# One column group per key tile: values times all four query tiles at once, partial sums added by a stack of identities

## The diff under test

The product with the values is made with all four query tiles at once: one matmul of 512 columns for each key tile, in the column group `kt % 4` of the array. The four column groups so hold partial sums, each of two key tiles, for all 512 queries. ScalarE copies 128x512 instead of 128x128. Instead of one transpose, four matmuls take 128 columns of the copy each as weights and multiply them with a stack of four 32x32 identities, which transposes them and adds the four partial sums.

```diff
     VW = 32
+    PARTS = P // VW
...
-        pv_sb = sb("pv_sb", [P, P])
+        pv_sb = sb("pv_sb", [P, GT * P])
+        stack = sb("stack", [P, VW])
...
                     for kt in range(part * 2, part * 2 + 2):
-                        for j in range(GT):
-                            ins = nc.tensor.matmul(pv_ps[j * VW:(j + 1) * VW, 0:P], v_head[slot][:, kt, :],
-                                                   probs_t[slot][:, kt, j * P:(j + 1) * P], start=kt == 0, stop=kt == KT - 1)
+                        c = kt % PARTS
+                        ins = nc.tensor.matmul(pv_ps[c * VW:(c + 1) * VW, :], v_head[slot][:, kt, :], probs_t[slot][:, kt, :],
+                                               start=kt < PARTS, stop=kt >= KT - PARTS)
...
                 def transpose_back(g):
-                    nc.tensor.transpose(back_ps[:, 0:P], pv_sb[:, :], ident[:, :]).then_inc(back_done, 1)
+                    for j in range(GT):
+                        ins = nc.tensor.matmul(back_ps[:, j * VW:(j + 1) * VW], pv_sb[:, j * P:(j + 1) * P], stack[:, :], start=True, stop=True)
+                    ins.then_inc(back_done, 1)
...
                 def copy_products(g):
                     act.wait_ge(pv_done, g + 1)
-                    nc.scalar.activation(pv_sb[:, :], pv_ps[:, 0:P], ACT.Copy).then_inc(pv_copied, 1)
+                    nc.scalar.activation(pv_sb[:, :], pv_ps[:, :], ACT.Copy).then_inc(pv_copied, 1)
...
+        "stack": np.tile(np.eye(32, dtype=np.float32), (P // 32, 1)),
```

More of the change, by code:

```diff
@@ L613, in _ @@
                 sp.dma_start(ident[:, :], io["ident"]).then_inc(ident_in, 16)
+                sp.dma_start(stack[:, :], io["stack"]).then_inc(ident_in, 16)
                 for t in range(ZSLOTS):
@@ L717, in head @@
                         transpose_probs(h, t, back=g - 2 if t % GT == 2 and not first else None)
-                pe.wait_ge(ident_in, 16)
+                pe.wait_ge(ident_in, 32)
                 scores_of(0, 0, 0)
@@ L1489 @@
         "sfc2_t": np.asarray(L0_ffn_sfc2).T, "sfc3_t": np.asarray(L0_ffn_sfc3).T,
-        "ident": np.eye(P, dtype=np.float32), "below": np.triu(np.ones((P, P)), 1).astype(ml_dtypes.bfloat16),
+        "ident": np.eye(P, dtype=np.float32), "stack": np.tile(np.eye(32, dtype=np.float32), (P // 32, 1)), "below": np.triu(np.ones((P, P)), 1).astype(ml_dtypes.bfloat16),
         "ones": np.ones((P, P), ml_dtypes.bfloat16),
```

## The program it belongs to

```python
# x: (8, 1024, 256) float32; 16 heads of width 16; 128 (batch, head) pairs
def attn(h):                                   # h = layernorm(x)
    q, k, v = (h @ W.T + b for each of q, k, v)          # (B, S, 16, 16)
    scores = einsum('bqhd,bkhd->bhqk', q, k) / 4
    pos_emb = dist_emb[MAX_POS - 1 + distance]
    scores += einsum('bqhd,qkd->bhqk', q, pos_emb)
    scores += einsum('bkhd,qkd->bhqk', k, pos_emb)
    probs = softmax(scores)
    return einsum('bhqk,bkhd->bqhd', probs, v)           # the change is here
x = x + attn(layernorm(x))
x = x + shared_ffn(layernorm(x)) + top2_of_16_experts(layernorm(x))
```

## Where the time went without the edit

| | before |
|---|---|
| median time | 5390.81 us |
| profiled execution, its own time | 5389.06 us |
| its span | 5387.4 us |
| busy TensorE matmul / weight load | 4632.2 us (86%) / 3650.2 us (68%) |
| busy VectorE / ScalarE / GpSimd | 3696.0 (69%) / 3176.3 (59%) / 363.1 (7%) us |
| share of the DMA engines' time in the stretch 2200 to 4650 us | 0.97, at 257 GB/s |
| granted TensorE clock in that stretch (1 is full speed) | 0.98 |

### Profiler output for the unedited kernel

How to read it: one execution, slowest core, us unless ns; L and a number is a source line. 1 busy time by engine, 2 the same in 40 slices (tenths; PEclk the granted TensorE clock), 3 DMA queues, 4 the chain that set the end, 5 groups by cost and what they waited for, 6 DMA issues and landing times. The chain is left out here.

```text
span 5387.4 us, 135398 instructions
## 1 busy us (share of the span) xinstructions
PE 4632.2 (86%) x47104; PEld 3650.2 (68%) x47104; DVE 3696.0 (69%) x6135; ACT 3176.3 (59%) x3984; POOL 363.1 (7%) x563
## 2 busy tenths in 40 slices
PE   6758888888898899899999999999999995887874
PEld 4448888888898899566666666666666663555553
DVE  4437776766676677788888888888888872444433
ACT  3446665665565666677777777777777771232221
POOL 0000000000000000000000000000000000223343
PEclk9868888888887888999999999999999997999987
DMA  8999999999999999999999999999999997234445
GB/s 198 226 254 373 360 367 362 354 375 357 356 376 359 357 368 362 254 265 271 266 267 262 261 264 261 263 267 264 268 251 267 261 236 251 98 114 160 138 161 179
DMA packets 1647273, 1475.36 MB, mean 274 GB/s; under 512 B 290640, under 2 KB 1467344, under 8 KB 1639056
## 3 DMA queue, kind: packets, MB, share of 16 engines
q1 hardware_dynamic: 1633744, 1432.32, 88.1%
q0 software_dynamic: 13440, 41.96, 2.3%
HBM read 793.44 MB, written 680.26 MB: 274 GB/s over the span
## 5 line engine op out<-in xcount | busy, mean ns | idle before, releaser
L533 DVE TENSOR_TENSOR z<-q_ps,units 128x1024 f32<-128x1024 f32 x1024 | 1246.4, 1224 | 608.1 <-PE q_ps L466 408.0
L508 ACT ACTIVATE units<-k_ps 128x1024 f32<-128x1024 f32 x1040 | 1093.7, 1059 | 764.6 <-PE k_ps L475 588.2
L787 DVE CUSTOM_DVE_ANT_0 scores<-qk_ps,a_z 128x1024 f32<-128x1024 f32 x1024 | 1251.9, 1223 | 356.8 <-DMA a_z<-z_all 241.2
L746 ACT ACTIVATE probs<-scores,minus_max 128x1024 f32<-128x1024 f32 x1024 | 1173.5, 1146 | 87.6 <-DVE minus_max L787 85.6
L686 PE MATMUL pt_ps<-a_ident,probs 128*128 128x128 f32 x8192 | 1104.2, 278 | 39.7 <-DVE probs_t L795 35.7
L475 PE MATMUL k_ps<-rising,keys 96*128 96x128 bf16 x8320 | 965.5, 272 | 145.9 <-DMA keys<-k_tiles_all 101.6
L466 PE MATMUL q_ps<-falling,queries 96*128 96x128 bf16 x8192 | 953.2, 272 | 114.9 <-DVE z L533 114.9
L686 PEld LDWEIGHTS pt_ps<-a_ident,probs 128*128 128x128 f32 x8192 | 893.9, 141 | 206.7 <-DVE probs_t L795 106.9
L475 PEld LDWEIGHTS k_ps<-rising,keys 96*128 96x128 bf16 x8320 | 877.8, 192 | 155.3 <-issue 105.7
L466 PEld LDWEIGHTS q_ps<-falling,queries 96*128 96x128 bf16 x8192 | 864.4, 193 | 125.3 <-DVE z L533 125.2
L753 ACT ACTIVATE probs_t<-pt_ps 128x512 f32<-128x512 f32 x1024 | 609.1, 595 | 339.8 <-PE pt_ps L686 339.7
(11 more groups left out here) (108 smaller groups left out, 2715.5 us busy)
## 6 DMA issues: line engine op xcount, KB each, us to landing
z_all<-z SPq DMA_DIRECT2D x1024, 512.0 KB, 9.0
a_z<-z_all SPq DMA_DIRECT2D x1024, 512.0 KB, 5.3
keys<-k_tiles_all SPq DMA_DIRECT2D x348, 256.0 KB, 8.1
queries<-q_tiles_all SPq DMA_DIRECT2D x96, 256.0 KB, 10.3
q_rows<-q_rows_all SPq DMA_DIRECT2D x768, 32.0 KB, 3.5
k_rows<-k_rows_all SPq DMA_DIRECT2D x768, 32.0 KB, 3.4
slots<-zeros SPq DMA_DIRECT2D x4, 6144.0 KB, 40.1
rows<-slots SPq DMA_DIRECT2D x48, 512.0 KB, 4.0
```

Of the source, the lines that this page charges most:

```text
L508: nc.scalar.activation(to, k_ps[step % 2].rearrange("p a c -> p (a c)").rearrange("p (k r q) -> p r q k", q=QS, r=STEPS), ACT.Copy).then_i ...
L533: nc.vector.tensor_tensor(z[step % SLOTS].rearrange("p q (c k) -> p q c k", k=QS), q_ps[step % 2].rearrange("p a (q c k) -> p (a q) c k", ...
L746: nc.scalar.activation(probs[t % 2][:, :], scores[t % GT][:, :], ACT.Exp, scale=-1.0, bias=minus_max[:, t % GT:t % GT + 1]).then_inc(exp_d ...
L787: nc.vector.tensor_tensor_reduce(out=scores[t % GT][:, :], in0=qk_ps[t % 2][:, :, :].rearrange("p a k -> p (a k)"), in1=z[t % ZSLOTS][:, : ...
```

## Expected

TensorE was taken to bound attention: 2.03 + 0.03 (old way back) + 0.38 (product) + 0.2 (new way back) = 2.64 us a step against 2.21; over 1024 steps 440 us more, so 5830 us, range 5700 to 6150.

## Measured

Run time went up by 8.7%.

The kernel after the change takes 5856.84 us (median, 5855.09 to 5865.39, 4 runs); the kernel before, on the same chip, 5386.96 us (5382.49 to 5401.09). The ratio is 1.0871, with a 95% interval of 1.0846 to 1.0895: slower by 470 us.

A forecast was written before the change was run, and what follows sets the result against it.

The forecast's parts named there:

- The step of TensorE without waits: In attention, where nothing is late: scores 0.53, values 0.57 and transposes 0.93 us, together 2.03 us a step.
- The product, +0.38 us a step: Values product in attention: two column groups, two passes of 0.43 us in a row, with overhead 0.95 us instead of 0.57.
- The dearer case named beside it: Values product: second group can't start before the first's second pass, so values take 1.4 us, time near 6290 us.
- The way back, +0.2 us a step: Transposing the product back: eight passes at 0.12 us take 0.9 us instead of 0.1, +0.2 us a step.
- The waits for z vanish under the longer step: VectorE's waits in attention for loads of z, 0.24 us a step, vanish under the 2.64 us step.
- What set the step before: Attention before: TensorE paces 2.03 of 2.21 us a step; most of the rest is VectorE waiting for z, 0.24 us.
- ScalarE's larger copy: ScalarE's copy in attention: the larger copy hides in ScalarE's slack, with no time added.
- The way to the other side: Values: four long passes at bf16 rate, 0.43 us; way back hides under z waits; about 5370 us; faster had 0.03.

## Looking back

### Why the prediction was right

**Main cause.** The change makes the product of the values and probabilities use two of the four 32-column groups of TensorE at a time, where it used four. TensorE needed 0.41 us more in each of 1024 steps for it. The second, smaller cause is the way back, the four matmuls that transpose the product and add its partial sums: 0.2 us a step. With the new product and the old way back `attend` took 268 us more than before, and the new way back on top of that 199.6 us more (2722.0 against 2522.4), together the 467.5 us that the stage lost.

Nothing else of the product changed in cost: with four key tiles a step for half of the queries each, so that all four groups work again, the product took 0.57 us a step as before the change, against 0.98 us after it, and the kernel took 5525.59 us against 5856.84. With both key tiles of a step in one group it took 1.83 us and the kernel 6730.63 us. So the time goes by the passes (MATMUL instructions of the trace) that stand in a row in one group: 0.43 us for 512 columns of float32, two for each key tile. Streamed columns in all are the same before and after. Fewer instructions gave nothing back: eight passes of 256 columns took the same 0.57 us as sixteen of 128.

**The step of TensorE without waits.** The forecast had scores 0.53, values 0.57 and transposes 0.93 us, 2.03 us in all, as the base. This held: the first and the last stand unchanged in the trace after, with TensorE's clock granted in full (1.00) in both.

**The product, +0.38 us a step.** It measured +0.41 (0.98 against 0.57). The mechanism was right and the size a little low: 0.1 us was put for what stands around the passes where 0.13 us was there, and the sum 0.86 + 0.1 was written as 0.95. This 0.03 us, 30 us over 1024 steps, is as much as the forecast of 5830 us lacks to the 5856.84 us measured. The Trainium skill says in TensorEngine Tiling (Array Packing), section Key Properties, that different tiles can execute their matmuls in parallel. The runs agree: 0.98 us in two groups, 1.83 us in one. The same section of the Trainium skill says that changing the tiling mode drains TensorE. The 0.13 us around the passes would fit that, but no run took the change of mode away, so its cause is not shown.

**The dearer case named beside it**, values of 1.4 us and about 6290 us if the second group could not start before the first's second pass, did not come about: the first passes of both groups start together (two at 3504.77 us, two at 3505.22).

**The way back, +0.2 us a step.** Right: eight passes took 0.91 us once in four steps, as forecast from the distance of the transposes (0.93 us for eight). They have only 32 columns to stream, a quarter of the transposes' 128, and go no faster. What the two have in common is a float32 weight load of 128x128 for each pass; that this load sets the distance is an inference that no run tested. The Trainium skill, in TensorE: Matmul & The Clock Gate, section LDWEIGHTS (loading the stationary operand), has a load go by its columns, at P/1.2 ns; by that rule an estimate for 128 columns is 107 ns, and the trace has a distance of 0.91/8 = 114 ns from pass to pass. The record of one such load, part of which lies beside its neighbours, is longer, 191 ns in the mean.

**The waits for z vanish under the longer step.** Right, to 0.8 us in the whole stage, and it is why the parts do not add. TensorE's own step before, with the old way back, is 2.06 us, and the stage took 2254.5/1024 = 2.20 us a step: 0.14 us of slack. With the new way back alone the kernel took 5452.58 us, and its stage 61 us longer, not 1024 x 0.2 = 205. With the new product alone it took 5658.47 us and its stage 268 us longer (2522.4 us), not 1024 x 0.41 = 420. Each alone uses up the slack of 1024 x 0.14 = 143 us, but the two together use it once: 205 + 420 - 143 = 482 us by this sum, 467.5 measured, while the two parts by themselves give 61 + 268 = 329. (The trace of before is of runs some 20 us slower than those beside which each part ran alone; with 20 us more for each part the two still give 369, well under 467.5.)

**What set the step before.** The forecast said that TensorE paces the step where nothing is late, and that VectorE's waits for z, 0.24 us a step, make up most of the rest. The rest is only 2.21 - 2.03 = 0.18 us, so this reading was loose: part of VectorE's waiting was hidden, and TensorE itself stood still for 0.13 us a step. Over the 1000 us in the middle of the stage the DMA engines were full (share 1.00, 263 GB/s) and TensorE was not. What the loads of a step need can be estimated from the share of DMA time and the step of each kernel: 1.00 x 2.21 us before, 0.97 x 2.26 with the new way back alone, 0.84 x 2.46 with the new product alone and 0.79 x 2.66 after, which is 2.07 to 2.21 us, at or above TensorE's own 2.06. No run made the loads cheaper, so this limit is read from the traces and not shown by an experiment. The change moved the stage from the DMA engines (share 0.79 after) to TensorE (1000.00 us busy of 1000).

**ScalarE's larger copy.** The forecast that it hides holds for the change: it grew from 278 to 603 ns, and TensorE has no gap in the middle of the stage. It is no general truth. In the kernel with four groups at work, whose step is 2.34 us, TensorE waited for ScalarE 0.31 us once in four steps, in the step behind the copy. With the new way back alone, where the copy is the old one of 277 ns and the step 2.26 us, these waits come to 1.2 us in the whole stage.

**The way to the other side**, sixteen short passes bound by their issue and four long ones at the bf16 rate, did not come about: a 512-column pass costs 0.425 us in the row, about twice the 0.22 us between the starts of the scores' two bf16 passes of 512 columns. Its other half, a way back hidden in the waits for z, holds only where the way back is new alone: 61 us of 205 were left to see there. With the new product in place there was no wait to hide in, and it cost 199.6 us.

### What to carry to other kernels

With weights of 32 columns, as here, count how many column groups have work at the same time, not instructions: the time is the longest row of passes in one group. Where sums are split over groups, let one burst touch all groups, with shorter rows of columns if need be. And before two costs of a change are added, find the slack of the stage: it pays for the first of them only, and a kernel that sits on the edge between two limits (here loads at some 2.1 to 2.2 us and TensorE at 2.06) shows each part alone cheaper than it is in company.

### What the runs showed that was not expected

- TensorE's step is 0.2 us longer with the new way back alone, and the waits of VectorE for z fell from 107.2 to 3.3 us in 1000, while the DMA engines still were busy for 0.97 of the time at 258 GB/s. Some waits had been expected to stay. The step that was enough to end nearly all of them, 2.26 us, is only 0.05 us longer than the one with them.
- The kernel with four groups at work got a new wait of TensorE for ScalarE, 32.8 us in 1000, in the step behind the 128x512 copy, which costs the kernel after nothing. It does the same sum as the change in 331 us less (331.5 us by the stage alone, 2390.5 against 2722.0), and is still 159 us slower than the kernel before.
